# A graph network on one core: out-degrees counted while the list is built, and the first attention pass's rows gathered once per tile of edges

### What is the reference?

```python
# layer 0, the first attention pass: one row h[src], a_src[src] per edge
h = (x @ W).reshape(n, HEADS, C_HEAD)
a_src = jnp.einsum('nhc,hc->nh', h, att_src)
e = a_src[src] + a_dst[dst]
e = jnp.where(e > 0, e, NEG_SLOPE * e)
ex = jnp.exp(e - m[dst])
s = jax.ops.segment_sum(ex, dst, num_segments=n)
out = jax.ops.segment_sum(h[src] * alpha[:, :, None], dst, num_segments=n)
# layer 1: the out-degree of each node
out_deg = jax.ops.segment_sum(ones, src, num_segments=N)
in_deg = jax.ops.segment_sum(ones, dst, num_segments=N)
ci = jnp.clip(out_deg, 1.0, None) ** (-0.5)
cj = jnp.clip(in_deg, 1.0, None) ** (-0.5)
```

### What was edited?

Three things are done together.

- Rows are gathered once per tile of edges instead of once per step: 196 units instead of 202. A step's rows are then read from `fetch` at the address of its tile, which SyncE reads from `erow` into registers: four DMAs of one tile for each group, in place of one DMA of four. Stores and loads of `fetch` move rows of 400 bytes in place of runs of 1600 bytes per partition. 38 units are made up to the end of the sort's tables, 72 in the build, 86 in the pass.
- The out-degrees are no longer counted in the pass. Each chunk of the build gets 16 more TensorE products (a row of ones against the one-hots of the sources that are there already), ScalarE copies the sums once per 8 chunks, and 34 products after the build add them up by block of nodes.
- The integer work, transposes and copies that made the low and high parts of the sources for the old count are gone; the sort's inputs are loaded earlier, since the tiles are read from them.

The core of the diff:

```diff
-KEPT_SORT, KEPT_KEYS = 30, 4
-KEPT_BUILD = LBODIES
+KEPT_SORT, KEPT_KEYS = 34, 4
+KEPT_BUILD = LBODIES + 4
-KEPT = STEPS // (2 * GROUP)
+KEPT = -(-REACHED // (2 * GROUP))
...
             def keep_unit(n, r):
...
-                sp.dma_start(fetch[bass.ds(at * 2, 2), :, :].rearrange("g p c -> p g c"),
-                             kept_rows[:, r, :, :].rearrange("p (g j) c -> p g (j c)", g=2)).then_inc(kept[r], 16)
+                sp.dma_start(fetch[bass.ds(at * (2 * GROUP * P), 2 * GROUP * P), :].rearrange("(t p) c -> p t c", p=P),
+                             kept_rows[:, r, :, :]).then_inc(kept[r], 16)
...
-            with sp.Fori(0, LBODIES // 2, 1) as i:
+            with sp.Fori(0, KEPT_BUILD // 2, 1) as i:
                 for part in range(2):
                     keep_unit(sp.snap(i + KEYS_AFTER // 2), part)
...
-            def load_rows(q, i):
+            def load_rows(q, i, units):
 
                 for r in range(2):
-                    sp.wait_ge(kept[r], i * 16 + 16 if isinstance(i, int) else sp.snap(i * 16 + 16))
-                sp.dma_start(gath0[:, q * GROUP:(q + 1) * GROUP, :].rearrange("p s c -> p (s c)"),
-                             fetch[bass.ds(i * GROUPS + q, 1), :, :].rearrange("a p c -> p (a c)")).then_inc(fetched[q], 16)
+                    sp.wait_ge(kept[r], units * 16 if isinstance(units, int) else sp.snap(units * 16))
+                at = nc.values_load_multi_w_load_instructions(
+                    erow[0:1, bass.ds(i * BODY + q * GROUP, GROUP)], engines=[mybir.EngineType.SP], min_val=0,
+                    max_val=(REACHED - 1) * P, skip_runtime_bounds_check_because="the setup writes at most (REACHED - 1) * P")[1]
+                for j in range(GROUP):
+                    sp.dma_start(gath0[:, q * GROUP + j, :], fetch[bass.ds(at[j], P), :]).then_inc(fetched[q], 16)
...
-                                            bass.IndirectOffsetOnAxis(ap=src_s[:, s:s + 1], axis=0)).then_inc(gathered[n % 2], 16)
+                                            bass.IndirectOffsetOnAxis(ap=src_t[:, s:s + 1], axis=0)).then_inc(gathered[n % 2], 16)
...
-            def build_chunk(r, i):
-                n1 = pe.snap(i * RING + (r + 1))
+            def build_chunk(c, i):
+                r = c % RING
+                n1 = pe.snap(i * (2 * RING) + (c + 1))
                 pe.wait_ge(hot, n1)
                 for j in range(BANKS_A):
+                    if j == BANKS_A - 1:
+                        if c == 0:
+                            pe.wait_ge(deg_free, i)
+                        for t in range(CH):
+                            k = c * CH + t
+                            m = mm(ps[:, BANKS_A, 0:P], marks[:, P - 1 - k:2 * P - 1 - k], hot_lo[:, r % 2, t // 2, :, t % 2],
+                                   start=(k == 0), stop=(k == P - 1))
+                        if c == 2 * RING - 1:
+                            m.then_inc(deg_full, 1)
                     pe.wait_ge(bank_free[j], n1)
...
-            def count_sources(q, i):
-                pe.wait_ge(histo[q], i + 1)
-                for t in range(GROUP):
-                    mm(ps[:, 3, 0:NB], src_lo[:, q % 2, t // 2, :, t % 2], src_hi[:, q % 2, t // 2, :, t % 2], start=False, stop=False,
-                       skip_group_check=True)
-
+            pe.wait_ge(deg_free, LBODIES // 2)
+            for c in range(LCOLS):
+                m = mm(ps[:, 3, 0:NB], step_deg[:, c * P:(c + 1) * P], step_hot[:, c, :], start=(c == 0), stop=(c == LCOLS - 1))
+            m.then_inc(s_setup_pe, 1)
...
+                chain(v.tensor_copy(step_hi[:, PAIR_COLS:], missing))
+                chain(v.tensor_tensor(step_hot, bc(step_hi, NB), mid(iota[:, 0:NB], LCOLS), ALU.is_equal))
...
-                    compare(src_lo[:, q % 2, :, :, :], lo_s, now + q * GROUP)
                     if old:
                         add(p, 3, pi, w, width)
-                    compare(src_hi[:, q % 2, :, :, :], hi_s, now + q * GROUP, NB).then_inc(histo[q], 1)
                     messages(q, i, H0, C0, 0, gath0)
```

More of the change, by code:

```diff
@@ L23 @@
 NSC = -(-STEPS // P)
-TURNS = [(k, c, min(c + 4, NSC)) for k in range(4) for c in range(0, NSC, 4)]
+TURNS = [(k, c, min(c + 4, NSC)) for k in range(3) for c in range(0, NSC, 4)]
 PITCH = 104
@@ L119 @@
 LTURNS = [(k, c, min(c + 8, LCOLS)) for k in range(2) for c in range(0, LCOLS, 8)]
-assert KEYS_AFTER % 2 == 0 and LBODIES % 2 == 0 and ITERS % 2 == 1 and 2 * ITERS == KEPT == KEPT_AHEAD + ITERS - 1
+assert KEYS_AFTER % 2 == 0 and LBODIES % 2 == 0 and ITERS % 2 == 1 and KEPT % 2 == 0 and KEPT_BUILD % 2 == 0 and LCOLS * 2 == LBODIES
 assert LISTS[-1][0] * P * P <= EDGES and MORE_LISTS % 2 == 0 and MORE_LISTS < W_LISTS and LIST_GROUPS < W_ROW and PAIRS < 4095
@@ L139, in gnn_stack @@
         row_dram = nc.dram_tensor("row_dram", [2, NSC * P], I32).ap()
-        fetch = nc.dram_tensor("fetch", [STEPS // GROUP, P, GROUP * T0], F32).ap()
+        fetch = nc.dram_tensor("fetch", [KEPT * 2 * GROUP * P, T0], F32).ap()
         key_dram = nc.dram_tensor("key_dram", [SORTED + 1, P + 1], I32).ap()
@@ L165, in gnn_stack @@
         far = sb("far", [1, 1], I32)
-        src_s = sb("src_s", [P, STEPS + BODY], I32)
-        drel_s, lo_s, hi_s = (sb(n, [P, STEPS + BODY], BF16) for n in ("drel_s", "lo_s", "hi_s"))
+        src_s = sb("src_s", [P, STEPS], I32)
+        src_t = sb("src_t", [P, KEPT * 2 * GROUP], I32)
+        drel_s = sb("drel_s", [P, STEPS + BODY], BF16)
         rows = sb("rows", [2, STEPS + BODY], I32)
@@ L180, in gnn_stack @@
         ones = sb("ones", [P, P])
-        zero_bf = sb("zero_bf", [P, P], BF16)
+        marks = sb("marks", [P, 2 * P], BF16)
+        zero_bf = marks[:, P:]
         eps = sb("eps", [P, 1])
@@ L206, in gnn_stack @@
         eattr = sb("eattr", [P, BODY, D])
[L208 to L215, removed]
         prod = tab[:, 0:GROUP * D].rearrange("p (j c) -> p j c", j=GROUP)
@@ L256, in gnn_stack @@
         msgs = sems("msgs", GROUPS)
-        histo = sems("histo", GROUPS)
+        deg_full = sem("deg_full")
+        deg_free = sem("deg_free")
         eloaded = sems("eloaded", GROUPS)
@@ L307, in gnn_stack @@
             "p (c e) -> p c e", c=NSC).bitcast(I32) for i in range(2))
[L308 to L313, removed]
+        f_src, f_dst, f_tile = (part[:, 0:2 * NSC * P].bitcast(F32).rearrange("p (c e) -> p c e", c=NSC) for part in qparts)
         mx_col = sb("mx_col", [P, 2], I32)
@@ L353, in gnn_stack @@
         paircol_i, hi_off, w_off = (small(MCOLS).bitcast(I32) for _ in range(3))
+        step_hi = small(LCOLS // 2).bitcast(BF16)
+        step_hot = eattr[:, :, :].rearrange("p s c -> p (s c)")[:, 0:LCOLS * NB // 2].bitcast(BF16).rearrange("p (c h) -> p c h", c=LCOLS)
+        step_deg = qparts[1][:, 0:LS]
+        past_n = tab[:, LS + 2 * P:LS + 2 * P + PAIR_COLS * NV].rearrange("p (c v) -> p c v", c=PAIR_COLS)
         past_v, past_w = (tab[:, LS + i * MCOLS * (NV - 1):LS + (i + 1) * MCOLS * (NV - 1)].rearrange(
@@ L422, in _ @@
                              allow_slow_non_contiguous=True).then_inc(s_rows, 16)
+            sp.wait_ge(s_ready, READY["sort"])
+            for t, n in ((sort_src, "src"), (sort_dst, "dst")):
+                sp.dma_start(t[:, 0:(SB - 1) * P].rearrange("p (b e) -> p b e", e=P),
+                             ins[n][0:(SB - 1) * P * P].rearrange("(b p e) -> p b e", p=P, e=P)).then_inc(s_lists, 16)
+                sp.dma_start(t[0:TILES - (SB - 1) * P, (SB - 1) * P:],
+                             ins[n][(SB - 1) * P * P:].rearrange("(p e) -> p e", e=P)).then_inc(s_lists, 16)
             sp.wait_ge(s_rows, 32)
@@ L435, in _ @@
             store_table(0, tab100)
[L437 to L442, removed]
             def keep_unit(n, r):
@@ L476, in _, with load_body @@
                 sp.wait_ge(chunk_moved[r], MOVED)
-            def load_rows(q, i):
+            def load_rows(q, i, units):
                 for r in range(2):
-                    sp.wait_ge(kept[r], i * 16 + 16 if isinstance(i, int) else sp.snap(i * 16 + 16))
-                sp.dma_start(gath0[:, q * GROUP:(q + 1) * GROUP, :].rearrange("p s c -> p (s c)"),
-                             fetch[bass.ds(i * GROUPS + q, 1), :, :].rearrange("a p c -> p (a c)")).then_inc(fetched[q], 16)
-            def load_body(i):
+                    sp.wait_ge(kept[r], units * 16 if isinstance(units, int) else sp.snap(units * 16))
[4 more added lines that the diff above has]
+                    sp.dma_start(gath0[:, q * GROUP + j, :], fetch[bass.ds(at[j], P), :]).then_inc(fetched[q], 16)
+            def load_body(i, units):
                 for q in range(GROUPS):
                     sp.wait_ge(msgs[q], i)
-                    load_rows(q, i)
+                    load_rows(q, i, units)
+            sp.wait_ge(s_wrap, 64)
             sp.wait_ge(s_ready, READY["listed"])
             for q in range(GROUPS):
-                load_rows(q, 0)
-            with sp.Fori(0, ITERS // 2, 1) as k:
+                load_rows(q, 0, 1)
```

(85 more changed lines are left out.)

### What did one profiled run look like?

How to read it: one execution, slowest core, us unless ns; L and a number is a source line. 1 busy time by engine, 2 the same in 40 slices (tenths; PEclk the granted TensorE clock), 3 DMA queues, 4 the chain that set the end, 5 groups by cost and what they waited for, 6 DMA issues and landing times.

```text
span 6510.7 us, 154980 instructions
## 1 busy us (share of the span) xinstructions
PE 5028.3 (77%) x41308; PEld 4321.7 (66%) x41309; DVE 4745.5 (73%) x14127; ACT 2282.9 (35%) x4082; POOL 3305.1 (51%) x3313
## 2 busy tenths in 40 slices
PE   2111666679999994999788888888888859998997
PEld 1111555578888883777677777777777747776775
DVE  7896999989999999666566666666666666665665
ACT  1000888855555553000344444444444430001000
POOL 5775777776777771000177777777777720000000
PEclk7555666655555555999799999999999969998998
DMA  4222888855555552788344444444444428885886
GB/s 86 67 63 42 290 290 290 290 168 141 141 142 142 142 141 65 245 268 264 111 118 118 117 118 118 117 118 117 118 118 117 117 59 267 268 261 175 268 268 203
DMA packets 758654, 1069.19 MB, mean 164 GB/s; under 512 B 346604, under 2 KB 488588, under 8 KB 758478
## 3 DMA queue, kind: packets, MB, share of 16 engines
q1 hardware_dynamic: 588210, 679.98, 34.8%
q0 software_dynamic: 131200, 245.76, 16.6%
q10 hardware_dynamic: 39168, 142.62, 5.4%
HBM read 831.94 MB, written 235.96 MB: 164 GB/s over the span
## 4 chain that ended last, share of the span: by engine, by line
PE 29%; DVE 27%; POOL 24%; issue 15%; DVEq 3%; DMA 1%; ACT 1%; SPq 0%; ACTq 0%; POOLq 0%
POOL gath L634 24%; PE ps L835 14%; PE ps L853 10%; DVE qp L1354 5%; DVE acc L1101 4%; DVE onehot_f L1494 4%; DVE gath L1494 2%; DVEq L378 2%; PE ps L773 2%; PE ps L663 2%; DVE logit L1560 1%; DVE logit L1573 1%; DVE dvals L1555 1%; DVE msg L1535 1%; DVE onehot L1080 1%
## 5 line engine op out<-in xcount | busy, mean ns | idle before, releaser
L624 POOL DMA_INDIRECT kept_rows<-table,src_s x1616 | 1690.4, 1046 | 662.1 <-issue 487.5
L634 POOL DMA_INDIRECT gath<-table,src_s x1616 | 1545.2, 956 | 549.5 <-issue 492.0
L710 PE MATMUL ps<-msg,onehot_f 128*128 128x101 f32 (+1 forms) x6464 | 1300.7, 365 | 42.6 <-DVE msg L1535 16.8
L710 PEld LDWEIGHTS ps<-msg,onehot_f 128*128 128x128 f32 x6464 | 1157.2, 269 | 113.9 <-DVE msg L1535 96.4
L835 PE MATMUL ps<-qp,tab 128*128 128x288 bf16 x6120 | 843.7, 287 | 141.7 <-DVEq L1072 141.7
L1620 DVE TENSOR_REDUCE msg<-ps 128x96 f32<-128x288 f32 x1473 | 664.8, 451 | 306.9 <-issue 163.8
L944 ACT ACTIVATE onehot_f<-onehot 128x512 f32<-128x512 bf16 x808 | 887.5, 1099 | 0.0
L1101 DVE TENSOR_TENSOR acc<-acc,ps 128x101 f32 (+1 forms) x3232 | 824.8, 255 | 39.5
L1723 DVE TENSOR_TENSOR tab<-gath,ps 128x384 f32<-128x384 f32 x404 | 223.9, 554 | 786.1 <-DMA gath<-table,src_s 778.6
L835 PEld LDWEIGHTS ps<-qp,tab 128*128 128x128 bf16 x6120 | 600.1, 98 | 295.4 <-issue 142.5
L948 ACT ACTIVATE msg<-logit 128x16 f32<-128x16 f32 (+1 forms) x808 | 179.7, 222 | 1640.9 <-DVE logit L1737 1126.6
(11 more groups left out here) (267 smaller groups left out, 6789.4 us busy)
## 6 DMA issues: line engine op xcount, KB each, us to landing
tab<-alist SPq DMA_DIRECT2D x612, 320.0 KB
alist<-tmp ACTq DMA_DIRECT2D x272, 512.0 KB
tab<-alist SPq DMA_DIRECT2D x528, 256.0 KB
fetch<-kept_rows SPq DMA_DIRECT2D x202, 400.0 KB, 3.2
gath<-fetch SPq DMA_DIRECT2D x404, 200.0 KB
eattr<-in_edge_attr SPq DMA_DIRECT2D x1616, 48.0 KB
onehot_f<-alist SPq DMA_DIRECT2D x153, 288.0 KB, 3.2
onehot_f<-alist SPq DMA_DIRECT2D x132, 256.0 KB, 3.5
```

The costliest lines, as they stand in the source:

```text
L624: pool.indirect_dma_start(kept_rows[:, n % 2, t, :], None, table[0], bass.IndirectOffsetOnAxis(ap=src_s[:, s:s + 1], axis=0)).then_inc(gat ...
L634: pool.indirect_dma_start(gath[:, q * GROUP + j, 0:2 * D], None, table[1], bass.IndirectOffsetOnAxis(ap=src_s[:, s:s + 1], axis=0)).then_i ...
L710: m = mm(ps[:, 6 + q % 2, t * PITCH:t * PITCH + width], onehot_f[:, q, t, :], source(t), start=True, stop=True)
```

### How fast was the old version?

| | us |
|---|---|
| median of 3 runs | 6513.01 (6504.66 to 6513.97) |
| the profiled execution, by its time | 6512.48 |
| its span in the profile | 6510.7 |
| build, about 640 to 1333 | 693 |
| first attention pass, about 1333 to 2516 | 1183 |

### What was expected?

VectorE, GpSimd and SyncE, at 10.4 to 10.5 us and coupled, bound the pass at 10.9 us per turn: 91 us gained. The build gives back 41 us, degree tables 5: net about 45, 6465 us, range 6370 to 6590.

### What happened to the run time?

The edit hardly moved the run time (+0.21%).

The changed kernel took 6527.6 us (6513.08 to 6533.49), the kernel before 6513.97 us (6503.25 to 6523.62), 19 runs each. The ratio is 1.0021 with an interval of 1.0015 to 1.0027: 14 us slower, where 45 us faster was forecast. The profiled execution took 6513.08 us (span 6511.3), at the fast end of its runs; its list passes at the end ran 13 us shorter than those of the profile before, so the shift is read at the end of the first attention pass, not at the end of the span.

What follows compares the result with a forecast made beforehand.

Steps and rivals of the forecast that it cites:

- The build's price: Build: GpSimd finishes 72 units instead of 68, 41 us more; the degree tables add about 5 us ahead of the pass.
- The degree tables' 5 us: Between build and first attention pass: the degree tables add about 5 us ahead of the pass.
- The fear that went with it: Build: TensorE keeps the 0.68 clock, chunks take 3.3 us instead of 2.55, build 200 us longer, time about 6620 us.
- The pass: First attention pass: takes 1092 us in sum, a gain of 91 us.
- The sum: First attention pass: three coupled engines give turns of 10.9 us, the last 15 turns 10.3 us; 1092 us in all.
- About 0.3 us per group leaves VectorE's chain: First attention pass: compares fill the wait for the exponential, so 1.2 us per turn leaves VectorE, 11.7 to 10.5 us.
- SyncE at 9.6 us of loads and 0.8 us for the store: First attention pass: sixteen row loads take SyncE 9.6 us per turn, its store and loop some 0.8 us.
- The gathers: First attention pass: GpSimd takes 1.30 us per gather without store waits, 10.4 us per unit of eight, one unit a turn.

### Why was the prediction wrong?

**The outcome.** The kernel became 14 us slower because it starts its first attention pass 39 us later and runs that pass only 25 us faster. The late start is GpSimd's: it must finish 72 units of gathers in the build where it had 68, VectorE was busy 93% of the build and GpSimd's 544 gathers there took 1.27 us each, so neither had room, and VectorE idles 34.6 us until the first rows land. With 68 units again, and nothing else altered, the pass started 34 us earlier and the kernel was 12.5 us faster than before the change. The counting of out-degrees in the build is the part that gains: alone, it made the kernel 59.1 us faster. The new gathering cost all of that and 14 us more, 73 us: 26 for the four more units in the build, and 47 for the rest.

**The build's price (forecast 41 us from four more units, 5 us from the degree tables): right in sum.** The start moved by 38.9 us; taking the four units back moved it by 34. The degree tables' 5 us were not seen: with the counting alone, tables included, the pass started at 1328.5 and in another such kernel at 1335.1, where it was 1335.8 before. The fear that went with it, that TensorE's doubled products would run at the granted clock of 0.68 and lengthen the build by 200 us, did not come true: the clock was 0.99, and the last pair of one-hots ended 8 us later than before. The Trainium skill says in "TensorE: Matmul & The Clock Gate", Part 1, that the default state is throttled and activity releases the throttle. The build agrees with that (0.68 at 445 us of busy time, 0.99 at 549 us), the pass doesn't show it: TensorE is busy 90% of it and is granted 0.50.

**The pass (forecast a gain of 91 us): this is the step that failed; it gained 25 us.** The sum took the turn from 11.7 to 10.9 us; it went from 11.62 to 11.37. Three terms of the sum failed. (It also counts one TensorE product removed per group where there are four; TensorE's time was not a term of it.)

1. *"About 0.3 us per group leaves VectorE's chain", 1.2 us per turn.* Only the counting alone, with gathers, stores and loads as before, tests this term: its turn fell by 0.49 us, from 11.62 to 11.13, and its pass by 50 us, not the 121 that 0.3 us on each of 404 groups would be. The stretch from the clamp to the messages did shrink by 0.30 us. But the two removed compares also covered VectorE's register load of the next block addresses (0.34 us). With them gone, VectorE's instruction sequencer waits for the exponentials, sends the messages, and only then reads the addresses, so in the changed kernel the next reduce starts 0.59 us after the messages instead of 0.47, and an undisturbed group went from 2.76 to 2.60 us. In the group across the loop's end the branch comes on top, and all 0.3 us are given back (3.04 us before, 3.06 after). And once in a turn the load is late (761 ns on average), as it mostly was before (701 ns), now with less to cover it: that group took 3.00 us before, 3.02 in the changed kernel, 2.78 with the counting alone. Putting the load ahead of the messages cost 52 us in the pass of the kernel with the counting alone, since it then holds up the messages: it is on the path at either place.

2. *SyncE at 9.6 us of loads and 0.8 us for the store, 10.4 us in a turn.* It took 2.54 us per group and 1.2 us for the store, 11.4 us per turn, and it had no wait left: with four loads and a register read per group and one store, no turn can be shorter than that, so 10.9 us could not come. Yet with one load instruction per group, and the same packets, the kernel took 6523.4 us, 16.5 over the kernel before and no better than the change: a second limit stood at the same 11.4 us, VectorE's own turn with its late load.

3. *What was not priced: the packets.* Rows now move in runs of 400 bytes, 2048 loaded and 1024 stored per turn, where they moved in 512 and 256 runs of 1600. With one load instruction per group and long loads, putting the stores back to long runs took 19 us from the pass (1147.9 to 1128.6); with the four loads left in place it took 2 us, since SyncE's work fills the turn there. Both limits gone, the pass was 17 us shorter than the changed kernel's 1145.9. That leaves some 7 us to the counting alone, which no run here separates, nor is it shown whether the loads' short packets cost anything by themselves. The Trainium skill gives 512 bytes in "DMA: Bandwidth & Descriptors", Specifications, as the least transfer for the full rate. The traces agree in direction: in the changed kernel a 400-byte packet took 28 ns on average against 84 ns for one of 1600 bytes before, 14 against 19 bytes per ns. How a store delays VectorE's register load is open. Short packets are not needed for it: the load was late in 66 of 76 turns of the kernel before. What long stores changed is when it ended, 2.21 us after the store was issued instead of 2.46.

**The gathers** were put at 1.30 us each and took 1.25 without waits in the pass, and GpSimd still waited 99 us for stores between 1500 and 2300 us, so it did not set the turn.

### What carries over to other kernels?

Before an instruction is taken off a busy engine, look at what runs beneath it: a wait for another engine, a register load and the loop's branch of the same sequencer were all hidden under these compares, and each gave back part of the gain. Where two engines reach the end of a stage together, work moved onto one of them is paid in full; take the two halves of a change apart, since here one gained 59 us and the other lost 73. And where removing one suspect gains nothing, it may be one of two limits at the same pace: here fewer instructions for SyncE alone gained nothing in the pass, long stores alone 2 us, and both together (with long loads too) 17 us.

### What did the runs show of the hardware?

- A register load from SBUF by VectorE's sequencer takes 341 ns as a rule. The one that began 0.8 to 2.1 us after a store of 400 KB was issued took up to 1022 ns. Over 1420 to 2300 us it was above 450 ns in 77 of 77 turns of the changed kernel, in 66 of 76 of the kernel before, in 76 of 76 with the load moved ahead, and in 43 of 79 with the counting alone, and never in the part of the changed kernel's pass without stores and gathers. The later after the store it began, the shorter it was: with the counting alone it took 0.62 to 0.93 us in the 40 turns in which it began about 1.5 us after, and 0.34 to 0.56 in the 39 in which it began about 1.9 us after.
- TensorE got 0.99 of its clock (the level of 2.4 GHz) in the build when its products doubled, up from 0.68, and 0.50 (the level of 1.2 GHz) in the pass, down from 0.55, when the count's small products left it. No wait of VectorE for TensorE is on record from 1420 to 2300 us in either kernel, so no cost of the lower clock shows there.
